# First loads reordered, and the first block's q, k, v issued ahead of the second block's patch convolution, in a small fused vision tower

**Trace summary.** One profiled execution on the slowest core, in us unless ns is written; L12 is line 12 of the kernel. 1 busy time (PEld: TensorE's weight loads), 2 busy tenths in 40 slices (PEclk: granted clock), 3 DMA queues, 4 the chain that ended last, 5 costly groups with the idle time before them and its releaser, 6 DMA issues.

```text
span 340.2 us, 6650 instructions
## 1 busy us (share of the span) xinstructions
PE 302.6 (89%) x2696; PEld 267.6 (79%) x2696; DVE 203.5 (60%) x448; ACT 150.5 (44%) x304; POOL 106.3 (31%) x72
## 2 busy tenths in 40 slices
PE   8688899897899988989899999998699897979992
PEld 6685768676688888979799998887568676869991
DVE  2552546787654568398444547466634769363884
ACT  2236636546485354174234534513423455704530
POOL 0081273414522233036842424321601403040011
PEclk9999999999999999999699999999955999997996
DMA  7950020120204002022211200110000000000001
GB/s 239 377 181 0 2 94 4 27 108 0 94 2 139 2 2 93 2 70 94 69 34 61 71 2 26 28 35 20 0 0 2 1 2 2 1 2 0 2 12 42
DMA packets 6558, 16.53 MB, mean 49 GB/s; under 512 B 1116, under 2 KB 3616, under 8 KB 6528
## 3 DMA queue, kind: packets, MB, share of 16 engines
q1 hardware_dynamic: 5584, 14.13, 12.9%
q10 hardware_dynamic: 944, 1.97, 1.8%
HBM read 15.22 MB, written 0.88 MB: 47 GB/s over the span
## 4 chain that ended last, share of the span: by engine, by line
PE 61%; DVE 18%; ACT 8%; issue 7%; DMA 3%; POOL 3%; SPq 0%; POOLq 0%; DVEq 0%; ACTq 0%
PE G L636 6%; PE R L663 5%; PE R L545 5%; PE R L547 5%; PE R L546 5%; DVE keys L1187 5%; PE R L699 3%; DMA keys<-in_x 3%; PE G L552 3%; ACT hid_tmp L994 3%; DVE NRM L1121 3%; PE G L534 3%; PE G L647 2%; PE G L556 2%; PE G L553 2%
## 5 line engine op out<-in xcount | busy, mean ns | idle before, releaser
L994 ACT ACTIVATE hid_tmp<-G,hcols_sb 128x288 f32<-128x288 f32 x84 | 37.2, 495 | 65.4 <-PE G L556 57.7
L1467 POOL TENSOR_TENSOR w_parts<-raw_w,w_parts 128x1536 fp32r<-128x1536 f32 (+1 forms) x12 | 38.2, 3181 | 62.8 <-DVE w_parts L1241 62.8
L545 PE MATMUL R<-w_parts,hid_hi 128*96 128x192 f32 x216 | 55.3, 256 | 0.8 <-DVE hid_lo L1235 0.7
L547 PE MATMUL R<-w_parts,hid_lo 128*96 128x192 f32 x216 | 55.0, 255 | 0.0
L546 PE MATMUL R<-w_parts,hid_hi 128*96 128x192 f32 x216 | 55.0, 255 | 0.0
L1235 DVE TENSOR_TENSOR hid_lo<-hid_tmp,hid_hi 128x576 fp32r<-128x576 f32 x33 | 34.4, 1048 | 23.9 <-ACT hid_hi L1006 23.6
L1461 POOL TENSOR_TENSOR rs<-shifted_var,mhalf 96x3 f32<-96x3 f32 (+3 forms) x13 | 12.7, 977 | 92.1 <-DVE shifted_var L1101 92.1
L545 PEld LDWEIGHTS R<-w_parts,hid_hi 128*96 128x96 f32 x216 | 35.6, 165 | 1.1 <-issue 1.1
L546 PEld LDWEIGHTS R<-w_parts,hid_hi 128*96 128x96 f32 x216 | 35.6, 165 | 0.0
L547 PEld LDWEIGHTS R<-w_parts,hid_lo 128*96 128x96 f32 x216 | 35.5, 164 | 0.0
L663 PE MATMUL R<-keys,QT 96*36 96x216 f32 x192 | 25.0, 378 | 4.3 <-POOL keys L1452 2.8
(11 more groups left out here) (179 smaller groups left out, 731.4 us busy)
## 6 DMA issues: line engine op xcount, KB each, us to landing
raw_w<-in_ew SPq DMA_DIRECT2D x4, 768.0 KB, 4.9
raw_w<-in_ew SPq DMA_DIRECT2D x4, 576.0 KB, 3.9
keys<-in_x SPq DMA_DIRECT2D x3, 288.0 KB, 5.8
keys<-in_x SPq DMA_DIRECT2D x1, 864.0 KB, 10.8
raw_w<-in_mw SPq DMA_DIRECT2D x1, 768.0 KB, 15.0
raw_w<-in_fw SPq DMA_DIRECT2D x1, 768.0 KB, 4.5
brows_sb<-in_brows ACTq DMA_DIRECT2D x1, 675.5 KB, 12.1
values<-in_conv_w ACTq DMA_DIRECT2D x2, 288.0 KB, 4.7
```

Source lines behind the costliest of these rows:

```text
L545: mm(o, w[0], m[0], start=start, stop=False)
L547: return mm(o, w[1], m[0], start=False, stop=stop)
L994: out_of(turn, A(tmp[:, u, :], gbanks(turn, 128, BLOCK)[:, u, :], ACT.Gelu, bias=hcols_sb[:, bias, 2 * i + u:2 * i + u + 1]))
L1467: g.tensor_tensor(lo, raw[i][:], hi.bitcast(F32), ALU.subtract).then_inc(ws_lo, 1)
```

**Starting point.**

| what | value |
|---|---|
| median of 3 runs | 338.12 us (337.31 to 342.04) |
| the profiled execution's own time | 342.03 us |
| its span | 340.2 us |
| granted TensorE clock, mean | 0.951 |
| PE busy | 302.6 us (89%) |
| DVE busy | 203.5 us (60%) |
| ACT busy | 150.5 us (44%) |
| POOL busy | 106.3 us (31%) |
| DMA | 16.53 MB, mean 49 GB/s |

**Reference program.**

```python
def _L0_tok_ref(pixel_values, conv_w, conv_b, pos_table):
    patches = lax.conv_general_dilated(pixel_values, conv_w, window_strides=(PATCH, PATCH), padding='VALID', ...)
    patches = patches + conv_b[None, :, None, None]
    embeddings = patches.reshape(B, HIDDEN, nb_h * nb_w).transpose(0, 2, 1)
    return embeddings + pos_table[pos_ids][None, :, :]

def _L0_attn_ref(x, w_qkv, b_qkv, w_proj, b_proj):
    qkv = x @ w_qkv + b_qkv
    ...
    A = jnp.einsum('bhnd,bhmd->bhnm', q, k)
    numerator = 1.0 + A + 0.5 * A * A
    attn = numerator / numerator.sum(axis=-1, keepdims=True)
    out = jnp.einsum('bhnm,bhmd->bhnd', attn, v)
    ...
    return out @ w_proj + b_proj

h = _L0_tok_ref(x, ...)
h = _layernorm(h + _L0_attn_ref(h, ...))     # 12 heads of 16
h = _layernorm(h + _L0_ffn_ref(h, ...))      # attention, MLP 768, and 4 experts (top 2)
h = _layernorm(h + _L1_attn_ref(h, ...))     # attention with one head
h = _layernorm(h + _L1_ffn_ref(h, ...))      # attention and MLP, two branches by half batch
```

**Modification.** The first block's `k`, `q` and `vt` stand ahead of the second block's `c` in the list, and the second block's `x` moves into the attention of the first block. The split of the second block's patches becomes a piece of its own, `cs`. The SP queue loads `qkv0` ahead of the second block's patches, and takes the second half of the positions and the rows `brows`; the ACT queue loads the convolution's bias row apart, the first half of the positions, and the identity ahead of the rest of the constants. The waits for `const` and `brows` move to the first users, and the bias is added to the positions for each block apart.

```diff
 def _order():
-    o = [("qs", 0), ("c", 0), ("c", 1), ("x", 0, 0), ("x", 0, 1), ("k", 0, 0), ("q", 0, 0), ("vt", 0, 0)]
-    o += _attend(0, 0, (), [], [("ws", 0, 0), ("qs", 1)], [("nop",)] + _front(0, 1)[1:])
+    o = [("qs", 0), ("c", 0), ("x", 0, 0), ("cs",), ("k", 0, 0), ("q", 0, 0), ("vt", 0, 0), ("c", 1)]
+    o += _attend(0, 0, (), [], [("ws", 0, 0), ("qs", 1)], _front(0, 1))
...
-RESIDUAL_AT = {("c", 0): ("A0", 0), ("c", 1): ("A0", 1)}
+RESIDUAL_AT = {("vt", 0, 0): ("A0", 0), ("c", 1): ("A0", 1)}
...
+        conv_b = sb("conv_b", [TILE, DIM])
...
             for t in range(BTILES):
                 load(f"x{t}", xp_sb[:, 0, t, :, :], x[:, 0, t, :, :])
+            load("qkv0", qkv_sb[0][:], qkv0)
             load(f"x{BTILES}", xp_sb[:, 1, :, :, :], x[:, 1, :, :, :])
-            load("qkv0", qkv_sb[0][:], qkv0)
+            load("pos1", pos_sb[:, bt(1), :], pos[:, bt(1), :])
+            load("brows", brows_sb[:], brows.partition_broadcast(128))
             load("proj0", proj_sb[0][:], proj0)
...
             def patches(b):
+                claim(("c", b))
...
                 if k == 0:
-                    pe.wait_ge(loaded["const"], 16)
+                    pe.wait_ge(loaded["ident"], 16)
                     wait_emptied(pe, ("c", b))
...
                 turn = ("v", a, b, j)
                 wait_full(act, turn)
+                if (a, b, j) == (0, 0, 0):
+                    wait_emptied(act, ("c", 1))
+                    act.wait_ge(loaded["const"], 16)
+                    act.wait_ge(loaded["brows"], 16)
...
-            act.dma_start(pos_sb, pos).then_inc(loaded["pos"], 16)
-            act.dma_start(const_sb[:], const).then_inc(loaded["const"], 16)
-            act.dma_start(brows_sb[:], brows.partition_broadcast(128)).then_inc(loaded["brows"], 16)
+            act.dma_start(conv_b[:], brows[0:DIM].partition_broadcast(TILE)).then_inc(loaded["conv_b"], 16)
+            act.dma_start(pos_sb[:, bt(0), :], pos[:, bt(0), :]).then_inc(loaded["pos0"], 16)
+            act.dma_start(const_sb[:, 0:HM_AT], const[:, 0:HM_AT]).then_inc(loaded["ident"], 16)
             act.dma_start(cols_sb[:], cols).then_inc(loaded["cols"], 16)
+            act.dma_start(const_sb[:, HM_AT:], const[:, HM_AT:]).then_inc(loaded["const"], 16)
             act.dma_start(gcols_sb[:], gcols).then_inc(loaded["gcols"], 16)
...
             A(conv_parts[0], conv_sb, ACT.Copy).then_inc(conv_hi, 1)
-            act.wait_ge(loaded[f"x{BTILES}"], 16)
-            for t in range(BTILES):
-                A(patch_parts[0][:, t, :, :], xp_sb[:, 1, t, :, :], ACT.Copy).then_inc(conv_hi, 1)
             act.wait_ge(loaded["cols"], 16)
             act.wait_ge(loaded["gcols"], 16)
-            act.wait_ge(loaded["const"], 16)
+            act.wait_ge(loaded["ident"], 16)
             A(idle[:], const_sb[:, 0:1], ACT.Exp)
-            act.wait_ge(loaded["brows"], 16)
             for kind, *at in SCALAR_ORDER:
                 if kind == "x":
                     channels(*at)
+                elif kind == "cs":
+                    act.wait_ge(loaded[f"x{BTILES}"], 16)
+                    for t in range(BTILES):
+                        A(patch_parts[0][:, t, :, :], xp_sb[:, 1, t, :, :], ACT.Copy).then_inc(conv_hi, 1)
...
             def patch_rows(b):
 
+                dve.wait_ge(loaded[f"pos{b}"], 16)
                 if b == 0:
-                    dve.wait_ge(loaded["pos"], 16)
-                    dve.wait_ge(loaded["brows"], 16)
-                    link(v.tensor_tensor(pos_sb, pos_sb, row("conv_b", TILE, TILES), ALU.add))
+                    dve.wait_ge(loaded["conv_b"], 16)
+                link(v.tensor_tensor(pos_sb[:, bt(b), :], pos_sb[:, bt(b), :],
+                                     conv_b[:].unsqueeze(1).broadcast_to([TILE, BTILES, DIM]), ALU.add))
                 wait_full(dve, ("c", b))
...
             v.tensor_tensor(conv_parts[1], conv_sb, conv_parts[0].bitcast(F32), ALU.subtract).then_inc(conv_lo, 1)
-            for t in range(BTILES):
-                dve.wait_ge(conv_hi, t + 2)
-                v.tensor_tensor(patch_parts[1][:, t, :, :], xp_sb[:, 1, t, :, :], patch_parts[0][:, t, :, :].bitcast(F32),
-                                ALU.subtract).then_inc(conv_lo, 1)
             for kind, *at in VECTOR_ORDER:
                 if kind == "c":
                     patch_rows(*at)
+                elif kind == "cs":
+                    for t in range(BTILES):
+                        dve.wait_ge(conv_hi, t + 2)
+                        v.tensor_tensor(patch_parts[1][:, t, :, :], xp_sb[:, 1, t, :, :],
+                                        patch_parts[0][:, t, :, :].bitcast(F32), ALU.subtract).then_inc(conv_lo, 1)
```

More of the change, by code:

```diff
@@ L395, in row @@
             return brows_sb[0:parts, i * DIM:(i + 1) * DIM].unsqueeze(1).broadcast_to([parts, n, DIM])
-        LOADS = [f"x{t}" for t in range(BTILES + 1)] + ["conv_w0", "conv_w1", "pos", "brows", "const", "cols", "gcols", "qkv0", "qkv1", "qkv2", "qkv3", "proj0",
-                 "proj1", "proj2", "proj3", "hcols", "gw", "eb2"]
+        LOADS = [f"x{t}" for t in range(BTILES + 1)] + ["conv_w0", "conv_w1", "conv_b", "pos0", "pos1", "ident", "brows", "const", "cols", "gcols", "qkv0", "qkv1", "qkv2",
+                 "qkv3", "proj0", "proj1", "proj2", "proj3", "hcols", "gw", "eb2"]
         loaded = {n: sem("loaded_" + n) for n in LOADS}
@@ L1424, in residual @@
                 if stage == "A0":
+                    pool.wait_ge(loaded["brows"], 16)
                     wait_emptied(pool, ("c", b))
@@ L1448, in spread_keys @@
             def spread_keys(a, b):
+                if a == 0:
+                    pool.wait_ge(loaded["const"], 16)
                 wait_emptied(pool, ("k", a, b))
@@ L1492, in _ @@
             link(g.memset(mhalf[:], -0.5))
-            pool.wait_ge(loaded["const"], 16)
-            pool.wait_ge(loaded["brows"], 16)
             for piece in ORDER:
```

**Forecast.** The first 28 us were taken as bound by loads, then a serial path; scores 3.3 us earlier, less 0.6 to 0.9 given back, net 2.6: 338.1 - 2.6 = 335.5 us, between 333.3 and 337.7.

**After the run.** The edit cost 2.0% of the run time.

| kernel | median | runs | ratio to the kernel before |
|---|---|---|---|
| before, same chip | 340.08 us (337.31 to 342.36) | 4 | 1 |
| changed | 347.23 us (343.66 to 348.43) | 4 | 1.0204, interval [1.0135, 1.0272] |
| changed, measured again later | 345.68 us (342.07 to 348.79) | 12 | 1.0097, interval [1.0056, 1.0138] |

Ratios leave out every execution that took over 1.5% more than its kernel's fastest one, medians take all. The change made the kernel slower in both measurements, by 2.0% and by 1.0%, where 335.5 us was forecast. The profiled execution took 348.43 us, its span is 346.6 us and its mean granted clock 0.933 (before: 342.03, 340.2 and 0.951).

What follows compares the result with a forecast made beforehand.

Steps and rivals of the forecast that it cites:

- The base of the forecast: Whole kernel before the change: its time was taken as 338.1 us, from which the gain was subtracted.
- A gain of 2.6 us: Whole kernel: scores starting 3.3 us earlier, less 0.6 to 0.9 us given back in the first attention, net 2.6 us.
- The step that failed: Start, first block: H at 12.8 us, then transposes and splits done at about 15.2 us.
- the 1.4 us of a projection, 4.9 of the convolution: PE before the scores: three projections at some 1.4 us each run to 19.4, the second convolution 4.9 more, to 24.3.
- the way from it to the scores: Start, first projection to first scores: 9.2 us, through projections and second convolution, with the spreading of keys hidden behind it.
- 24.4 forecast: First attention: its scores start near 24.4 us in place of 27.7, 3.3 us won.
- The first layer's weights: Loads at the start: qkv0 needs about 2.5 MB ahead of and with it, so lands near 9.4 us.
- The split weights: Start, DVE and POOL: after a 0.75 us cast and POOL's 3.63 us, the split weights are there at about 14.5.
- The second block's transposes in the attention: First attention: the second block's transposes and split (0.84 us ACT, 0.92 DVE) move in, giving back 0.6 to 0.9 us.
- It should reach the end: Rest of the kernel: nothing later changes, so the net 2.6 us should reach the end, at 335.5 us.
- The strongest way to the other side: Start: late qkv0 or small constants, DVE standing at its cast, stalled attention ACT chain; together 4 us, about 339.5; no own chance.
- The rival that the loads' new order costs the time: Loads at the start, a follow-up's rival: reordered loads alone cost 3 to 7 us above the kernel before; no chance given.

**Why the prediction was wrong.**

The forecast was 335.5 us, 2.6 below the kernel before. Measured were 347.2 us against 340.1 (ratio 1.0204 [1.0135, 1.0272]), and in a second measurement 345.7 against 341.4 (1.0097 [1.0056, 1.0138]): slower by 1 to 2%. The base of the forecast, 338.1, was itself low, the median of three executions: four gave 340.1, and 48 more 341.4. A gain of 2.6 us in full would have ended at 337.5 to 338.8.

**The main cause is a wait that the change left where it was.** ACT waits, ahead of all its pieces, for `gcols`, 12 KB that only the second layer needs. That load landed at 17.25 us in the trace before and at 17.87 and 17.01 in the two of the changed kernel. Before the change ACT could start its first piece behind it only at 20.27, so the wait was free. After the change the first block's transposes, which that piece splits, were done at 14.26, and it started at 18.05; PE stood idle for 5.53 us. With the wait moved to the first user, and nothing else, the first attention's scores started at 26.35 us in place of 30.40 (29.84 in the second trace), and the kernel took 342.15 us, ratio 1.0043 [0.9979, 1.0108], in place of 347.23 or 345.68.

**The step that failed** is the forecast that the first block's transposes and splits are done at about 15.2 us; they were at 19.43. It took the first block's path as free once H (the first block's rows behind the convolution) and the split weights were there, and didn't ask what ACT waits for in program order. The wait stands in the changed code, two lines from waits that the change had moved, and the load's issue at 4.05 and its 13.2 us to landing were in the trace of the kernel before.

**A second term was missing: the clock.** The forecast took every matmul at full speed (the 1.4 us of a projection, 4.9 of the convolution). PE's clock fell to 0.50 (1.2 GHz) between 16 and 17 us, more than 2 us into the idle time, and came back between 23 and 24. With all waits kept and PE fed idle matmuls through the gap, the clock stayed at 1.00 and the way from the first projection to the scores took 9.0 us in place of 10.6. The miss at the start adds up: the first projection was forecast at 15.2 and came at 19.79 (4.6 us, of which 4.0 went with the moved wait, where it came at 15.81), the way from it to the scores was forecast as 9.2 us and took 10.6 (1.4 us); 24.4 forecast, 30.40 measured. The Trainium skill, TensorE: Matmul & The Clock Gate, "What's actually happening", says that the throttled state is the default and that activity releases it; the filled gap agrees, and so does the fall within 5.53 idle us.

**The rest of the sum came out at the start, in part by luck.** The first layer's weights were forecast to land near 9.4 us; DVE waited for them until 11.21. The split weights were forecast for 14.5 and were there at about 15.1 (POOL's part, 12.12 + 2.99), because 9.4, 0.75 and 3.63 add up to 13.8 and not to 14.5, and POOL took 2.99 us in place of 3.63. The kernel without the wait and with PE kept busy started its scores at 24.74 us, where 24.4 was forecast, and reached a mark in the attention, DVE's cast of the MLP's weights, at 39.17 where the kernel before has 41.83: 2.66 us earlier, the forecast's 2.6. The second block's transposes in the attention gave back 0.3 us in one comparison, less than the 0.6 to 0.9 forecast.

**"It should reach the end" is not shown.** The kernel without the wait and with PE kept busy measured 341.18 us against 341.43, ratio 0.9964 [0.9910, 1.0019], which is 1.2 us by the ratio; 2.66 us would be 0.9922, inside the interval but not its middle. In the kernel with only the wait moved the cast is 1.06 us early and the ratio 1.0043. Part of the scatter goes with the mean granted clock of the execution: among the 48 executions of the kernel before, the four at 0.970 took 336.73 to 336.84 us, the one at 0.927 took 346.93. A straight line through time and clock, with one slope for both kernels (2.6 to 2.8 us for 0.01), gives an estimate of the difference at the same clock: 1.1 us less for the kernel without the wait and with PE kept busy (12 executions against 23), 0.7 less with only the wait moved (10 against 25), 1.9 more for the changed kernel (12 against 23). So about 1.1 of the 2.66 us are seen at the end. The mean clock was 0.951 in the first of these, 0.946 in the changed kernel and 0.953 in the kernel before it; where the rest of the gain goes stays open.

**The size of the first measurement may in part be chance.** Its profiled execution has a stretch at 0.50 from 47.4 to 54 us that costs 3.0 us. The second trace of the same kernel has none there, and the kernel that is faster at the start has it from 42.9 to 48.6. So the change does not bring it each time; whether it makes such a stretch more likely there, these traces don't show. What the change costs in both traces is the start: 2.7 and 2.1 us at the scores, 3.0 and 2.4 at the cast. Even that can be covered: the second trace has the same span, 340.2 us, as the trace of the kernel before, which has more time at 0.50 later on (a mean clock of 0.951 against 0.955).

**The strongest way to the other side** was named as the first layer's weights or the small constants landing late, with DVE standing at its cast of those weights ahead of the first block's rows, at 339.5 us. Its first half happened, but small: the cast waited until 11.21, the addition of the bias stood behind it until 11.89, and so the first block's rows H were begun at 12.67, though the convolution was done at 11.89, and finished at 13.42 where 12.8 was forecast. That is the 0.6 us by which the first projection came late (15.81) even with the ACT wait moved. The large cost was a small constant too, but it landed within 0.6 us of where it had landed before; another engine, ACT, waited for it, ahead of work that now came earlier.

**The rival that the loads' new order costs the time** is partly true: with the new loads and the old order of the work the kernel had ratio 1.0073 [1.0019, 1.0126], its second block's patches landing 0.7 us later and the clock falling in the wait for them. It isn't the cause of the late scores in the changed kernel, as the same loads without the ACT wait start them 1.4 us ahead of the kernel before.

**What to carry to other kernels.**

Before work is moved ahead of its old place, list every wait that each engine passes ahead of it in program order, also those for data that this work doesn't use, and look up when each lands: here a 12 KB load that lands at 17.9 us undid what a new order of loads and work had won. Put the wait for a constant at its first user. When a trace is to show why a kernel of this kind is slower by a per cent, take a second trace of it: here one stretch at the low clock was worth 3 us, and it was there in one trace of the changed kernel and absent in the other.

**What the runs showed of the hardware that was not expected.**

- **A queue's last load did not come earlier with fewer bytes.** The change took ACT's queue from 1.97 MB to 1.13 MB, and `gcols` at its end landed at 17.87 and 17.01 us in two traces, where it was about 17.25. The packets went from 944 to 1056, and the SP queue's bytes from 14.13 to 15.05 MB. The page, DMA queues (packets, MB, share of 16 engines), before and after:

```profile
q1 hardware_dynamic: 5584, 14.13, 12.9%
q10 hardware_dynamic: 944, 1.97, 1.8%
```

```profile
q1 hardware_dynamic: 5840, 15.05, 13.5%
q10 hardware_dynamic: 1056, 1.13, 1.2%
```

  The forecast counted bytes, 2.5 MB ahead of and with the first layer's weights, and had them land near 9.4 us; DVE waited for them until 11.21. The Trainium skill, DMA: Bandwidth & Descriptors, "Queues, rings and completion order", says that an engine takes turns between queues packet by packet; a landing that moved by 0.6 us or less while the queue's bytes fell by 43% and its packets rose by 12% is in line with it, but no run here varied the packets alone, and the other queue's bytes rose in the same change.
- **Short idle times lowered the clock in some traces and not in others.** The trace before shows 2.6 us without matmuls (12.0 to 14.6) and a clock of 1.00 behind it; with the new loads and the old order of the work the same gap of 2.6 us (12.75 to 15.35) was followed by 0.53 from 15.3 to 18.5, and in the kernel with only the ACT wait moved two gaps of 1.41 and 1.79 us by 0.58 from 16 to 20. With both gaps filled it was 1.00.
- **The kernel before itself scatters by 3%:** 336.73 to 346.93 us in 25 executions on one chip, and the changed kernel's executions from 342.07 to 348.79. The low stretches are the visible part of that; profiled executions at a mean clock of 0.933 and 0.955 of the same kernel took 348.43 and 342.07 us.
